# A fused cross-attention and two-expert block on eight cores: packed inputs, smaller weight chunks, token-stationary gate/up and a new order of calls

## The chip, the cores and the metric

The kernel runs on all 8 cores of one Trainium2 chip. Each core works on 4 of 32 sequences (256 tokens) with its own copy of the weights, and no core talks to another. The metric is the device time of the slowest core in microseconds.

## The reference, cut to what matters

```python
# layer 0, per sequence of 64 tokens; D = 256, ctx has 128 columns
memory_proj = memory @ W_mem.T                                  # 64 x 256
attn = softmax(x @ memory_proj.T / sqrt(D))
memory_context = attn @ memory_proj
gate = sigmoid(concat([x, memory_context]) @ W_gate.T + b_gate)
x = rmsnorm(x + gate * memory_context) * norm_w
# layer 1, vm picks per token one of two experts v / l
xn = rms_norm(x, ln_in_w)
q, k, v = where(vm, xn @ v_qkv, xn @ l_qkv)                     # 16 heads of 16, rotary on q and k
x = x + where(vm, ctx @ v_dense, ctx @ l_dense)                 # ctx: causal attention
ci = rms_norm(x, ln_post_cross_w)                               # cross attention, 16 heads of 8
x = x + softmax(ci @ cq_w, enc @ ck) @ cv @ cdense_w
mi = rms_norm(x, ln_post_attn_w)                                # MLP, inner width 688
x = x + where(vm, silu(mi @ v_gate) * (mi @ v_up) @ v_down,
                  silu(mi @ l_gate) * (mi @ l_up) @ l_down)
```

All values are fp32. The kernel gets its precision in the large products from a split into a high and a low part in the fp32r format: a*b is ah*bh + ah*bl + al*bh, three products.

## The kernel before, in words

A core has two tiles of 128 tokens (t = 0, 1), each two sequences. Everything is written by hand: each engine has one list of calls, executed in that order, and semaphores tie the lists together. The eight PSUM banks are SC(t,0), SC(t,1), G(t) and H(t). Expert choice needs no branch: each token's row is multiplied by two 0/1 diagonals (`diag`), so that the transposed input has one copy per expert, and the products of both experts are added up in one PSUM group.

**Opening.** PE starts with 12 products on zeros (`keep_warm`), then forms the memory scores in plain fp32 (`xw`: W_mem and x transposed), the softmax of layer 0 (`softmax0` on DVE), the gate (`gate_x`, the product GM of W_mem with the gate weights, `context_gate`) and the fused row `f`. SP issues the loads in order: xw, cx, fixed, pos, w_l0, mask, ln, trig_tab, b_gate, two qkv chunks, x_tok, norm0, w_late, ln_mlp, and then chunks 2 to 9 through a ring of three stage slots of 1536 columns.

**Weights.** There are 10 chunks: two qkv (1536 columns), dense (1024), four gate/up (1392), two down (1280) and a rest. Each lands in a slot of `stage`, is rounded to `hi` by ACT (`split_chunk`, line 246; chunk 0 by DVE), and its remainder `lo` is taken by POOL (`split_lo`, line 724; DVE shares chunks 0 and 1). A slot is loaded again when its `lo` is done.

**Attention.** `qkv_high`, `qkv_low` and `qkv_values` make q, k, v of a tile; DVE applies the rotation (`rotary`) and spreads k over `kblk` (`k_out`). `scores` fills two banks in 32-row strips; the second pair of strips waits for the first because both pairs share the banks (`strip_mm`). Then, for each half c: DVE takes the maximum (L588) and subtracts it (L590, `less_top`) into `sm`, ACT takes the exponential in place (L328), PE transposes four blocks (L938), ACT copies them back, PE multiplies by v (`values`). DVE normalises (`context`), PE applies `dense`. The cross attention (`cross_scores`, `probs(t, 1, c)`, `cross_dense`) has the same form. Both tiles go through a stage one right after the other, before the next stage begins.

**MLP.** Weights are stationary and 256 tokens move:

```python
for k in range(KD):
    for e in range(E):
        mm(o, gu_hi[:, k, e, w], t_hi[:, k, e, :], u + k + e == 0, False)
        mm(o, gu_lo[:, k, e, w], t_hi[:, k, e, :], False, False)
```

A unit n of 128 inner columns takes 24 such products (the sixth, of 48 columns, takes 12 for gate and up together), so that h comes out with inner columns on partitions, ready to be the stationary operand of `down`. It starts when both tiles' inputs are ready. ACT does the tanh (L379) and rounds h, DVE multiplies (L643, L647), POOL takes h_lo (L745). `down(0)` has 6 units of 3 products of 512 columns; `down(1)` does the two experts one after the other in 256 columns each. Then DVE adds the residual (`result`, L492) and SP stores the tile.

`mm` is line 790 and the transposes have lines of their own (826, 898, 904, 938, 962, 980, 992). ACT's copy is line 246 whatever it copies.

Of the kernel before, what the change touches and what calls it, by code (L numbers as in the profile page):

```python
# [12 lines left out]
I32 = mybir.dt.int32  # L13
# [17 lines left out]
UP_LEFT = 64  # L31
UNITS = FULL + 1
EPS = 1e-6
MASKED = -1e30
VB, CVB = 2 * HD + 2, 2 * CHD + 2
GU = FULL * 2 * P + UP_LEFT + LEFT
QKV = 3 * D
STAGE = 2 * QKV
RING = 3
HALF = FULL * 2 * D // 2  # L40
EPS_COL = D


def build_program(nc, a, out):
    with ExitStack() as ctx:  # L45
# [11 lines left out]
        gu_hi, gu_lo = sb("gu_hi", [P, KD, E, GU], F32R), sb("gu_lo", [P, KD, E, GU], F32R)  # L57
        down_hi, down_lo = sb("down_hi", [P, UNITS, E * D], F32R), sb("down_lo", [P, UNITS, E * D], F32R)
        stage = sb("stage", [P, RING, STAGE])
        w_late = sb("w_late", [P, 2 * C + KD * C + D])  # L60
# [3 lines left out]
        with (nc.sbuf_tensor("xw", [P, KD * C + KD * TOK], F32) as xw,  # L64
              nc.sbuf_tensor("cx", [P, TOK + 2 * C], F32) as cx,
              nc.sbuf_tensor("w_l0", [P, KD * D + KD * D + 2 * D], F32) as w_l0,
# [3 lines left out]
              nc.sbuf_tensor("x_tok", [P, NT, D], F32) as x_tok):  # L70
            pass
        HB = 3
        hb = sb("hb", [P, HB, TOK])
        h_hi, h_lo = sb("h_hi", [P, UNITS, TOK], F32R), sb("h_lo", [P, UNITS, TOK], F32R)
        up_left = sb("up_left", [LEFT, TOK])
# [22 lines left out]
        fixed = sb("fixed", [P, P + S + 8])  # L98
        ident, causal, consts = fixed[:, 0:P], fixed[:, P:P + S], fixed[:, P + S:P + S + 8]
        ident_r, causal_r = sb("ident_r", [P, P], F32R), sb("causal_r", [P, S], F32R)  # L100
        ln = sb("ln", [P, 3, KD])
        qkv_scale = sb("qkv_scale", [P, KD])
        norm0, ln_mlp = sb("norm0", [P, D]), sb("ln_mlp", [P, D])
        b_row, ones_row = sb("b_row", [1, D]), sb("ones_row", [1, P])
        mask_in = sb("mask_in", [P, 2, NT], I32)
        mask_is1, pick, pick_half = sb("mask_is1", [P, 2, NT]), sb("pick", [P, E, NT]), sb("pick_half", [P, E, NT])
        pos_i, pos_f, pos_neg = sb("pos_i", [S, S], I32), sb("pos_f", [S, S]), sb("pos_neg", [S, S])
        onehot = sb("onehot", [S, 2, S])
        trig_tab = sb("trig_tab", [S, 2 * HD])
        trig, trig_s = sb("trig", [P, 2, HD]), sb("trig_s", [P, NT, 2, HD])  # L110
        top0, sum0 = sb("top0", [P, NT]), sb("sum0", [P, 2, NT])
        top = sb("top", [P, NT, 2, 8])
# [10 lines left out]
        w_gate_x = w_l0[:, KD * D:2 * KD * D]  # L123
        w_ctx = w_l0[:, 2 * KD * D:]
        at_cq, at_cdense = 2 * C, 2 * C + KD * C
        w_ckv, w_cq = w_late[:, 0:2 * C], w_late[:, at_cq:at_cdense]
        w_cdense = w_late[:, at_cdense:]
# [11 lines left out]
        def unit_bank(n):  # L139
            return SC(n // 2 % NT, n % 2)  # L140


        SC0, P0T, GM_CK, TRIG_CV, Q0 = SC(0, 0), SC(0, 1), SC(1, 0), SC(1, 1), H(1)
# [28 lines left out]
        xtok_in, raw_in = sem("xtok_in"), sems("raw_in", RING)
# [1049 lines left out]
```

## Time and profile before

| what | us |
|---|---|
| median of 3 runs (102.84 to 112.2) | 103.08 |
| the profiled execution | 103.64 |
| its span, slowest core (core 1) | 101.9 |
| outside the span | 1.74 |
| spans of the eight cores | 98.5 to 101.9 |
| busy in the span: PE / DVE / ACT / POOL | 88.0 / 44.6 / 45.5 / 40.2 |

The span runs from the first to the last instruction of a core. "Busy" of PE counts overlapping products once. The clock column is the granted clock of TensorE as a share of 2.4 GHz, 0.50 being 1.2 GHz.

### The profile page before, as it was taken

Reading aid. Unit: us, or ns where it says so; the run is one execution under the profiler, and the core shown is the slowest. Engines: PE = TensorE matmul, PEld = TensorE weight load, DVE = VectorE, ACT = ScalarE, POOL = GpSimd, SP = SyncE. Lnnn points to the kernel's source line nnn. Section 1 sums busy time; section 2 is a strip of 40 time slices with the busy share of each in tenths; the row PEclk is TensorE's granted clock in tenths of the full one; section 3 lists DMA queues with packets and bytes.
Section 4 is the critical chain, followed back from the end, with each engine's and each line's share of the span. In section 5 each row is a group of like instructions: output and inputs, shape, how many; then the busy total and the mean of one; then the engine's idle time right before and its main releaser. Section 6 shows DMA issues by size and latency. Waiting matters only on the chain.

```text
span 101.9 us, 1712 instructions; the slowest of 8 cores (98.5 to 101.9 us)
## 1 busy us (share of the span) xinstructions
PE 88.0 (86%) x668; PEld 70.5 (69%) x668; DVE 44.6 (44%) x111; ACT 45.5 (45%) x106; POOL 40.2 (39%) x40
## 2 busy tenths in 40 slices
PE   5890199989999997999775899899899999999990
PEld 5660165546789974788553657788699999985870
DVE  1004376007551949995264079424913332260311
ACT  5030030118599949997748537935601222241000
POOL 6000148002874735899697966002100221152000
PEclk9998555555799999999999999999999999999999
DMA  1849999560061080065771000000000000000101
GB/s 22 282 78 279 321 319 350 142 238 0 0 208 79 11 245 31 0 199 154 211 211 65 0 6 0 0 0 6 0 0 0 0 0 6 0 0 0 52 0 52
DMA packets 3257, 9.08 MB, mean 89 GB/s; under 512 B 769, under 2 KB 1410, under 8 KB 3250
## 3 DMA queue, kind: packets, MB, share of 16 engines
q1 hardware_dynamic: 3250, 8.98, 29.0%
q8 instruction: 5, 0.08, 0.3%
q14 instruction: 2, 0.02, 0.1%
HBM read 8.72 MB, written 0.26 MB: 88 GB/s over the span
## 4 chain that ended last, share of the span: by engine, by line
PE 55%; DMA 13%; ACT 10%; POOL 9%; SPq 3%; issue 3%; DVE 3%; POOLq 1%; DVEq 0%; ACTq 0%
PE ps L790 53%; DMA trig_tab<-in_trig_tab 8%; POOL gu_lo L724 6%; DMA stage<-in_w_down 5%; ACT gu_hi L246 2%; ACT down_hi L246 2%; POOL down_lo L724 1%; ACT vblk L246 1%; PE ps L938 1%; ACT res L246 1%; POOLq L45 1%; ACT sm L328 1%; POOL h_lo L745 1%; DVE sm L590 1%; DVE top L588 1%
## 5 line engine op out<-in xcount | busy, mean ns | idle before, releaser
L724 POOL TENSOR_TENSOR gu_lo<-stage,gu_hi 128x1392 fp32r<-128x1392 f32 x4 | 12.7, 3178 | 4.0 <-ACT gu_hi L246 4.0
L790 PE MATMUL ps<-idle 128*128 128x256 f32 x63 | 12.7, 333 | 1.2 <-DVE idle L660 1.2
L745 POOL TENSOR_TENSOR h_lo<-hb,h_hi 128x256 fp32r<-128x256 f32 (+1 forms) x6 | 4.4, 736 | 16.9 <-ACT h_hi L246 16.9
L790 PEld LDWEIGHTS ps<-idle 128*128 128x128 f32 x63 | 10.0, 218 | 1.6 <-DVE idle L660 1.2
L790 PE MATMUL ps<-t_hi,gu_hi 128*128 128x256 f32 (+1 forms) x44 | 10.7, 281 | 0.0
L790 PE MATMUL ps<-t_hi,gu_lo 128*128 128x256 f32 (+1 forms) x44 | 10.6, 281 | 0.0
L790 PEld LDWEIGHTS ps<-t_hi,gu_hi 128*128 128x128 f32 (+1 forms) x44 | 8.3, 188 | 0.0
L790 PEld LDWEIGHTS ps<-t_hi,gu_lo 128*128 128x128 f32 (+1 forms) x44 | 8.2, 187 | 0.0
L724 POOL TENSOR_TENSOR down_lo<-stage,down_hi 128x1280 fp32r<-128x1280 f32 (+1 forms) x3 | 7.1, 2365 | 2.3 <-ACT down_hi L246 2.3
L724 POOL TENSOR_TENSOR qkv_lo<-stage,qkv_hi 128x384 fp32r<-128x384 f32 x2 | 4.3, 2166 | 8.7 <-ACT qkv_hi L246 6.9
L643 DVE SCALAR_TENSOR_TENSOR hb<-hb,ps 128x256 f32<-128x256 f32 (+1 forms) x6 | 2.5, 420 | 11.9 <-ACT hb L379 11.9
L379 ACT ACTIVATE hb<-ps 128x256 f32<-128x256 f32 (+1 forms) x6 | 2.3, 383 | 12.1 <-PE ps L790 12.1
L588 DVE TENSOR_REDUCE top<-ps 128x8 f32<-128x512 f32 x8 | 5.4, 680 | 3.5 <-PE ps L790 3.5
L790 PE MATMUL ps<-down_hi,h_hi 128*128 128x256 f32 (+3 forms) x18 | 6.3, 348 | 0.1
L790 PE MATMUL ps<-t_lo,gu_hi 128*128 128x256 f32 (+1 forms) x44 | 6.2, 280 | 0.0
L790 PE MATMUL ps<-w_l,xw 128*128 128x256 f32 x12 | 6.1, 661 | 0.0
L729 POOL TENSOR_TENSOR rms<-mean_sq,minus_half 128x1 f32<-128x1 f32 x6 | 3.3, 549 | 6.9 <-ACT vblk L358 6.9
L790 PE MATMUL ps<-qkv_hi,t_hi 128*128 128x512 f32 (+1 forms) x16 | 5.7, 359 | 0.0
L790 PE MATMUL ps<-down_lo,h_hi 128*128 128x256 f32 (+3 forms) x18 | 5.7, 318 | 0.0
L790 PE MATMUL ps<-down_hi,h_lo 128*128 128x256 f32 (+3 forms) x18 | 5.7, 317 | 0.0
L590 DVE TENSOR_TENSOR sm<-ps,top 128x512 f32<-128x512 f32 x8 | 5.5, 691 | 0.3
L790 PEld LDWEIGHTS ps<-t_lo,gu_hi 128*128 128x128 f32 (+1 forms) x44 | 5.6, 187 | 0.0
(164 smaller groups left out, 195.9 us busy)
## 6 DMA issues: line engine op xcount, KB each, us to landing
stage<-in_w_gu SPq DMA_DIRECT2D x4, 696.0 KB, 5.0
stage<-in_w_qkv SPq DMA_DIRECT2D x2, 768.0 KB, 9.8
stage<-in_w_down SPq DMA_DIRECT2D x2, 640.0 KB, 5.3
w_l<-in_w_l SPq DMA_DIRECT2D x1, 640.0 KB, 8.9
stage<-in_w_dense SPq DMA_DIRECT2D x1, 512.0 KB, 10.6
xw<-in_xw SPq DMA_DIRECT2D x1, 384.0 KB, 3.7
w_late<-in_w_late SPq DMA_DIRECT2D x1, 384.0 KB, 10.4
cx<-in_cx SPq DMA_DIRECT2D x1, 256.0 KB, 4.2
```

Of the source, the lines that this page charges most:

```text
L45: with ExitStack() as ctx:
L246: return act.activation(out_, in_, ACT.Copy, scale=scale)
L328: act.activation(x, x, ACT.Exp, scale=float(HD) ** -0.5 if k == 0 else rms[:, 2, t:t + 1]).then_inc(exp_r[k], 1)
L379: act.activation(hb[r, n % HB, :], ps[r, unit_bank(n), 0:TOK], ACT.Tanh, scale=0.5).then_inc(th_r, 1)
L588: dve.tensor_reduce(highest, src, AX_X, ALU.max).then_inc(top_r[k], 1)
L590: dve.tensor_tensor(to, src, highest.unsqueeze(2).to_broadcast([P, 8, S]), ALU.subtract).then_inc(low_r[k], 1)
L643: dve.scalar_tensor_tensor(out=h, in0=h, scalar=1.0, in1=bank[:, 0:TOK], op0=ALU.add, op1=ALU.mult).then_inc(tg_r, 1)
L724: pool.tensor_tensor(lo[:, cols], stage[0:rows, n % RING, cols], f32(hi[:, cols]), ALU.subtract).then_inc(w_lo_r[n % RING], 1)
L729: pool.tensor_tensor(rms[:, n, t:t + 1], mean_sq[:, n, t:t + 1], minus_half[:, :], ALU.pow).then_inc(rms_r[n], 1)
L745: pool.tensor_tensor(h_lo[r, n, :], hb[r, n % HB, :], f32(h_hi[r, n, :]), ALU.subtract).then_inc(h_lo_r, 1)
L790: return pe.matmul(o, lhs, rhs, start=start, stop=stop, skip_group_check=True)
L938: last = pe.transpose(ps[:, SC(t, c), i * P:(i + 1) * P], sm[:, t, c, i * P:(i + 1) * P], ident)
```

## The change

- **Loads.** Ten small loads are packed into three: `gxf` (the x part of the gate weights, identity, masks, ln, rotation table, positions, types; 818 columns) comes second, `xn` holds x_tok and norm0, `w_late` also ln_mlp. `w_l0` loses the x part. Only b_gate remains small.
- **Chunks.** 15 chunks of at most 1024 columns in a ring of five slots. Four qkv chunks (768), dense (1024), six gate/up (1024, 1024, 704 columns, for k = 0 and 1), three down, one rest. `lo` of chunks 0 to 3 goes to DVE, all others to POOL, in a written order that alternates with the norms: 5, 4, 6, 8, root(2,0), 9, 10, 13, root(2,1), 7, root(3,0), 14, 11, root(3,1), 12. `diag` moves from POOL to ACT.
- **Scores.** The four strips have a bank each (SC, SC, G, H), so the wait between pairs is gone. DVE takes only the maximum; PE subtracts it with a product of minus identity, and ACT's exponential reads PSUM.
- **MLP.** Tokens are stationary and up to 512 gate/up columns move; one tile at a time, in three parts. h comes out with tokens on partitions and is turned by PE (`turn_h`); its low part is DVE's (`h_low`). The last unit of `down(1)` lies twice, in the two row halves, and its six products alternate between halves and banks.
- **Order.** The two tiles' stages are interleaved on PE: `gate_up(0, 0)` stands before `cross_dense(1)`. Idle products: 63 before, 31 after. The residual of the cross attention is added by DVE and no longer by PE. The gate's bias is two fp32r products instead of two fp32 ones.

```diff
-RING = 3
+RING = 5
-STAGE = 2 * QKV
+STAGE = 8 * P
+PARTS = tuple(min(WIDE, INNER - at) for at in range(0, INNER, WIDE))   # WIDE = 256
...
             sp.dma_start(xw[:, :], a["xw"]).then_inc(xw_in, 16)
+            sp.dma_start(gxf[:, :], a["gxf"]).then_inc(gxf_in, 16)
             sp.dma_start(cx[:, :], a["cx"]).then_inc(cx_in, 16)
             sp.dma_start(b_row[:, :], a["b_gate"]).then_inc(b_in, 16)
+            sp.dma_start(w_l0[:, 0:KD * D + D], a["w_gate_m"]).then_inc(gate_m_in, 16)
+            load_chunk(1)
             load_chunk(0)
+            sp.dma_start(xn[:, :], a["xn"]).then_inc(xn_in, 16)
+            load_chunk(2)
+            load_chunk(3)
+            load_chunk(4)
             sp.dma_start(w_late[:, :], a["w_late"]).then_inc(late_in, 16)
+            # then chunks 5 6 8 7 9 10 13 11 14 12
...
+            def less_top(t, k, c):                       # PE
+                pe.wait_ge(top_r[k], 2 * t + c + 1)
+                for j in range(2):
+                    last = mm(ps[:, strip_bank(t, 2 * c + j), 0:2 * P], minus_r[:, :],
+                              top[:, t, c, 4 * j:4 * j + 4].unsqueeze(2).to_broadcast([P, 4, S]), False, True)
+                last.then_inc(low_r[k], 1)
...
             def probs(t, k, c):                          # ACT
-                act.activation(x, x, ACT.Exp, scale=...)
+                act.activation(sm[:, t, c, :].rearrange("p (j n) -> p j n", j=2), half_banks(t, c), ACT.Exp, scale=...)
...
+            def gate_up(t, j):
+                pe.wait_ge(mit_hi_r, t + 1)
+                o = ps[:, part_bank(t, j), 0:2 * PARTS[j]]
+                for k in range(KD):
+                    n = GU_CHUNK + KD * j + k
+                    pe.wait_ge(w_lo_r[n % RING], turn(n))
+                    for e in range(E):
+                        mm(o, t_hi[:, k, e, tile(t)], gu_part(gu_hi, j, k, e), k + e == 0, False)
+                        mm(o, t_hi[:, k, e, tile(t)], gu_part(gu_lo, j, k, e), False, False)
+                pe.wait_ge(mit_lo_r, t + 1)
+                for k in range(KD):
+                    for e in range(E):
+                        last = mm(o, t_lo[:, k, e, tile(t)], gu_part(gu_hi, j, k, e), False, k + e == KD + E - 2)
+                last.then_inc(gu_mm, 1)
+            def turn_h(t, j):
+                pe.wait_ge(h_r, part_count(t, j))
+                for n in blocks_of(j):
+                    at = (n - 2 * j) * P
+                    if n < FULL:
+                        last = pe.transpose(ps[:, turned_bank(t, j), at:at + P], h[:, t, n * P:n * P + P], ident)
+                        continue
+                    for r in (slice(0, HALF), slice(HALF, P)):
+                        last = mm(ps[r, turned_bank(t, j), at:at + P], h[:, t, INNER - HALF:INNER], ident)
+                last.then_inc(ht_mm, 1)
...
+                def left_units():                        # in down(1)
+                    terms = [(h_hi, down_hi), (h_hi, down_lo), (h_lo, down_hi)]
+                    for i, (lhs, rhs) in enumerate(terms):
+                        for e, bank in enumerate((H(t), G(t))):
+                            r = slice(HALF * e, HALF * e + HALF)
+                            mm(ps[:, bank, 0:D], lhs[r, FULL, tile(t)], rhs[r, FULL, e * D:(e + 1) * D], ...)
```

PE's list after the change, from the opening's products to the end (repeated idle products left out):

```python
q0_product(); gate_x(1,0); gate_x(0,0); scores0(); gate_x(1,1); gate_x(0,1); gm_product(); probs0_t()
gate_bias(0); attend0(); gate_bias(1); trig_product(); context_gate(0); context_gate(1)
fused_t(0); fused_t(1); qkv_high(0,0); qkv_high(1,0); qkv_high(0,1); qkv_low(0); qkv_values(0)
qkv_high(1,1); keys_t(0); qkv_low(1); queries_t(0); qkv_values(1); mask(0); scores(0); mask(1)
queries_t(1); less_top(0,0,0); keys_t(1); less_top(0,0,1); probs_t(0,0,0); scores(1); probs_t(0,0,1)
values(0,0,0); less_top(1,0,0); values(0,0,1); less_top(1,0,1); ctx_kv(); context_t(0); probs_t(1,0,0)
dense(0); probs_t(1,0,1); values(1,0,0); cross_input_t(0); values(1,0,1); cross_q(0); context_t(1)
cross_scores(0); dense(1); less_top(0,1,0); less_top(0,1,1); probs_t(0,1,0); cross_input_t(1)
probs_t(0,1,1); values(0,1,0); cross_q(1); values(0,1,1); cross_scores(1); cross_context_t(0)
less_top(1,1,0); cross_dense(0); less_top(1,1,1); probs_t(1,1,0); probs_t(1,1,1); values(1,1,0)
values(1,1,1); mlp_input_t(0); cross_context_t(1); gate_up(0,0); cross_dense(1); gate_up(0,1)
turn_h(0,0); mlp_input_t(1); gate_up(0,2); turn_h(0,1); gate_up(1,0); turn_h(0,2); gate_up(1,1)
turn_h(1,0); gate_up(1,2); turn_h(1,1); down(0); turn_h(1,2); down(1)
```

## Rows read from the trace of the kernel before

**Rows 1.** Busy by stretch, core 1: PE, PEld, DVE, ACT, POOL (x), clock, DMA share, GB/s.
```profile
0.70:26.10 25.40, 19.32 (x59) 12.71 (x60) 8.64 (x28) 5.89 (x14) 6.69 (x10) 0.67 0.66 204
26.10:37.80 11.70, 11.70 (x68) 10.30 (x67) 6.01 (x17) 9.55 (x29) 7.04 (x10) 0.98 0.35 108
37.80:56.40 18.60, 15.03 (x186) 11.29 (x184) 12.34 (x29) 15.52 (x28) 15.02 (x5) 1.00 0.43 125
56.40:72.30 15.90, 15.18 (x162) 11.53 (x162) 8.37 (x19) 8.86 (x23) 6.81 (x7) 1.00 0.01 2
72.30:99.20 26.90, 26.72 (x197) 24.67 (x197) 8.78 (x18) 5.71 (x15) 4.41 (x6) 1.00 0.02 5
```

**Rows 2.** PE's instructions in order of time, opening, core 1 (start, us).
```profile
4.49 1.86 PE L790 MATMUL ps<-xw 128*128 128x256 f32 x4 [0.40 <-DMA xw<-in_xw]
12.25 0.60 PE L790 MATMUL ps<-trig_tab,onehot 64*128 64x32 f32 x2 [4.54 <-DMA trig_tab<-in_trig_tab]
15.94 2.08 PE L790 MATMUL ps<-w_l,xw 128*128 128x256 f32 x4
26.12 1.21 PE L790 MATMUL ps<-diag,f 128*128 128x256 f32 x4
28.99 1.03 PE L790 MATMUL ps<-diag,f 128*128 128x256 f32 x4
```

**Rows 3.** Busy time of PE in four stretches of core 3 (x), clock.
```profile
9.00:11.00 2.00, 1.74 (x6) 0.70 1.00 369
11.00:15.00 4.00, 4.00 (x10) 0.50 0.87 226
15.00:20.00 5.00, 4.55 (x14) 0.50 0.98 271
26.00:29.00 3.00, 3.00 (x21) 1.00 0.34 134
```

**Rows 4.** A load with its time to landing; PE's stretch of core 1 with GB/s.
```profile
xw<-in_xw SPq DMA_DIRECT2D x1, 384.0 KB, 3.7
...
11.00:12.00 1.00, 0.00 (x0) 0.50 0.97 326
```

**Rows 5.** Instructions in order of time, from the scores on, core 1.
```profile
38.32 1.47 PE L790 MATMUL ps<-kblk,q_t 32*64 32x128 f32 x32
43.56 0.66 PE L938 MATMUL ps<-fixed,sm 128*128 128x128 f32 x4
54.79 1.27 ACT L246 ACTIVATE down_hi<-stage 128x1280 fp32r<-128x1280 f32 x1 [0.44 <-DMA stage<-in_w_down]
56.39 0.71 PE L790 MATMUL ps<-x_t,w_late 128*128 128x128 f32 x4 [1.59 <-ACT x_t L246]
```

**Rows 6.** Groups of instructions by shape: busy us, mean ns.
```profile
L588 DVE TENSOR_REDUCE top<-ps 128x8 f32<-128x512 f32 x8 | 5.4, 680 | 3.5 <-PE ps L790 3.5
L590 DVE TENSOR_TENSOR sm<-ps,top 128x512 f32<-128x512 f32 x8 | 5.5, 691 | 0.3
L246 ACT ACTIVATE sm<-ps 128x512 f32<-128x512 f32 x8 | 4.7, 585 | 1.2 <-PE ps L938 1.2
L246 ACT ACTIVATE dense_hi<-stage 128x1024 fp32r<-128x1024 f32 x1 | 1.1, 1061 | 0.0
L485 DVE TENSOR_TENSOR qkv_lo<-stage,qkv_hi 128x1152 fp32r<-128x1152 f32 x2 | 2.7, 1358 | 0.1
L724 POOL TENSOR_TENSOR dense_lo<-stage,dense_hi 128x1024 fp32r<-128x1024 f32 x1 | 2.4, 2406 | 2.1 <-ACT dense_hi L246 2.1
```

**Rows 7.** Instructions in order of time, MLP and end, core 1.
```profile
73.82 0.35 PE L790 MATMUL ps<-t_hi,gu_hi 128*128 128x256 f32 x1
89.40 0.40 PE L790 MATMUL ps<-down_hi,h_hi 128*128 128x512 f32 x1
92.60 0.39 PE L790 MATMUL ps<-down_hi,h_lo 128*128 128x512 f32 x1
99.22 0.48 DVE L492 SCALAR_TENSOR_TENSOR y<-ps,pick_half,res 128x256 f32<-128x256 f32 x1 [2.04 <-PE ps L790]
```

More of the change, by code:

```diff
@@ L250, in split_chunk @@
                 _, rows, cols, hi, _ = chunks[n]
[L251 to L252 removed]
+                act.wait_ge(raw_in[n % RING], 16 * turn(n))
+                copy(hi, stage[0:rows, n % RING, 0:cols]).then_inc(w_hi_r[n % RING], 1)
             def squares(n, t):
@@ new lines, in split_h @@
+            def split_h(t, j):
+                act.wait_ge(ht_mm, part_count(t, j))
+                hi, _, turned = turned_parts(t, j)
+                copy(hi, turned).then_inc(h_hi_r, 1)
+            act.preload_act_table(ACT.Exp)
+            mask_tables()
+            q0_out()
+            bias_high()
+            exp0()
+            gm_out()
+            p0_t_out()
+            split_chunk(1)
+            am_out(0)
+            diagonals(0)
+            trig_out()
+            am_out(1)
@@ new lines, in gm_product, with trig_product, gate_x @@
+            def gm_product():
+                pe.wait_ge(gate_m_in, 16)
+                for k in range(KD):
+                    last = mm(ps[:, GM, 0:D], w_mem[:, k * C:(k + 1) * C], w_gate_m[:, k * D:(k + 1) * D], k == 0, k == KD - 1)
+                last.then_inc(gm_mm, 1)
+            def trig_product():
+                pe.wait_ge(pos_done, 5)
+                mm(ps[:, TRIG, 0:2 * HD], onehot[:, :, :], trig_tab).then_inc(trig_mm, 1)
+            def gate_x(t, k):
+                pe.wait_ge(gxf_in, 16)
@@ L1075, in _ @@
+            trig_product()
             context_gate(0)
-            gate_x(1)
             context_gate(1)
+            warm_gate()
+            warm_gate()
+            warm_gate()
+            warm_gate()
+            warm_gate()
+            warm_gate()
             fused_t(0)
-            ctx_kv()
+            fused_t(1)
             qkv_high(0, 0)
-            fused_t(1)
+            qkv_high(1, 0)
             qkv_high(0, 1)
+            qkv_low(0)
             qkv_values(0)
-            qkv_low(0)
@@ L1141, in _ @@
+            turn_h(0, 0)
             mlp_input_t(1)
-            keep_warm(5, SC(0, 0))
-            for n in range(UNITS):
-                gate_up(n)
-            for t in range(NT):
-                down(t)
+            gate_up(0, 2)
+            turn_h(0, 1)
+            gate_up(1, 0)
+            turn_h(0, 2)
+            gate_up(1, 1)
+            turn_h(1, 0)
+            gate_up(1, 2)
+            turn_h(1, 1)
+            down(0)
+            turn_h(1, 2)
+            down(1)
 def kernel(**inputs):
```

869 lines of the change are left out of this document (470 added, 399 removed).

## The prediction

> **What bounds the kernel now.** I read the busy time by stretch first, then PE's instructions in order of time, then the chain of waits. The stretches [rows 1] show two kernels in one. From 72.3 us PE is never idle (26.7 of 26.9 us): the MLP is bound by columns through the array. Before that no engine is full, and each stage ends on a hand-over. In the opening PE counts as busy for 19.3 of 25.4 us only because it runs at 1.2 GHz: two fp32 products of 256 columns (four records) take 2.08 us there and 1.03 at the full clock [rows 2]. PE stood idle for 4.54 us until trig_tab landed, a small load behind large ones. The clock then stayed at 0.50 for over ten us, on core 3 too, where PE was busy for all of 11 to 15 us [rows 3]: plain fp32 work after a pause does not soon bring it back. From 37.8 to 56.4 us ACT has 15.5 of 18.6 us of work and PE waits for it: x2_t comes 1.6 us late since ACT stands at a chunk in its list whose load has not landed [rows 1, 5]. I take four stages, by start times: to the first fused_t 26.12, to scores(0) 38.32, to the first gate/up product 73.82, to PE's last product 99.1; then a tail of 2.8 [rows 2, 5, 7].
>
> **Opening: 26.1 becomes 15.6.** trig_tab and positions leave the path: they come in gxf, second in the queue. xw took 3.7 us to land; the queue then moves about 0.33 MB/us [rows 4]. xw, gxf and cx are 1.07 MB, so cx should land near 6.4 us, the gate weights (1.47 MB) near 7.6, chunk 1 at 8.8, chunk 0 at 10, xn at 11.2, chunk 3 at 13.7. PE's 15 idle products and q0 end at 6.5 (1.86 us, rows 2, still at half clock); two gate_x, then scores0 end at 8.7. DVE's softmax (five small operations of 0.3, an exponential on ACT, and four operations on the types now placed between) gives p0 at 11.1. The transpose and its copy end at 11.9. Here ACT's list has split_chunk(1), 0.8, ahead of am_out(0), then diagonals(0), 0.6, ahead of am_out(1); context_gate(0) starts at 13.05 and context_gate(1) at 14.1. fuse(0) stands on DVE behind the two lo parts of chunks 1 and 0 (1.358 us for 1152 columns [rows 6], 0.9 each) and ends at 15.5. gate_x, GM and the bias lie under the softmax at no cost; without that cover they cost about 2 us.
>
> **To scores(0): 12.2 becomes 11.8.** The product list is the same (some 8.5 us of PE for both tiles). It now waits for lo of chunk 3, fourth on DVE behind fuse, split_hi(3) and weigh: 19.7. Then qkv_low(0), the rotation after trig_scale(0) at 21.8 (ACT has chunk 4 ahead of it), queries at 25.7, qkv_values(1) to 27.1, scores(0) at 27.4. The move of chunk 2 and 3 to DVE costs DVE 1.8 us and lies beside PE's products. POOL's list is 9600 columns at 2.35 ns [rows 6], 22.5 us, over 45 us: it is idle between chunk 8 (33) and root(2,0) (41), since the list holds root ahead of chunk 9. Nobody needs chunk 9 before 60.
>
> **To the first gate/up product: 35.5 becomes 28.5.** Per half tile the subtraction (0.69 on DVE) goes; DVE keeps 0.68 for the maximum, and PE adds two products of 256 columns, 0.23 us of array and about 0.4 to the hand-over [rows 6]. No row shows an exponential from two banks; I take the copy from PSUM, 0.585, against the 0.62 to 0.72 in place; 0 to 0.15 either way per piece, eight pieces. scores was 1.47 with two pairs in turn [rows 5]; with four banks between 0.7 (both pairs at once) and 1.47; I take 0.8, nearer to the half. What matters more is the interleaving: tile 1's attention lies under tile 0's dense and cross products. Walked along the lists: values(0,0,1) ends at 33.7, dense(0) at 37.7, x2(0) at 38.8; ck_blocks (1.6) and chunk 10 on ACT hold back tile 1's probabilities, values(1,0,1) ends at 40.6; cross_scores(0) at 42.9, dense(1) 44.3, cross_scores(1) 49.7, exp(1,1,1) 52.2, values(1,1,1) 54.8, mlp_input_t(0) 55.8, first gate/up product 55.9. The check is ACT: between 26.1 and 72.3 it has 33.9 us of work in 46.2 [rows 1]; the list of these stages stays almost the same (the part of tile 1 that goes behind gate/up is about 2.5, chunk 2 and `diag` add 2). So ACT has 33.5 us in the 40.3 from 15.6 to 55.9, 83% against 73%. It can't end before 49; with the old share it would end at 61.5. My value lies between, since the old 1.6 us stall behind a load goes: chunk 13 waits for a slot free at 33, and is asked for at 42.4. Where it goes, ck_blocks is late next.
>
> **MLP: 25.3 becomes 26.4.** 132 products of 256 columns took 15.58 us, 0.118 each; 512 columns take 0.229 (14 steps from 89.40 to 92.60) [rows 7]. So 48 of 512 and 24 of 352 columns are 11.0 + 3.8 = 14.8: only 0.8 gained, as the rate is by columns. turn_h adds ten transposes, at 0.66 for four [rows 5] 1.3 in all, and two pairs of fp32 products, 0.5. down was 9.7, with about a microsecond of starts around the short unit: 18 products of 512 columns are 4.1, 30 of 256 are 3.6, and the last unit of tile 1 is 0.4 if its two row halves run side by side and 0.7 if they don't; with a start at each group 8.4. Moved behind gate_up(0,0) are cross_dense(1), a transpose and mlp_input_t(1), 1.4. Sum 14.8 + 1.8 + 8.4 + 1.4 = 26.4. The last three are no gain and no loss in themselves: tile 1's input now comes while PE has tile 0's products; without that cover the path would carry tile 1's norm, some 3 us. ACT and DVE per part: 0.8 and 1.3 against 2.8 of PE, hidden. POOL is done with chunk 7 at 52.6, needed at 59. On SP the load of chunk 12 waits for that slot, with nothing behind it but the stores; it lands near 57, ACT rounds it after tanh(0,2), and POOL is done at 69, needed at 75. If POOL were 6 us later, PE would wait for both.
>
> **Sum.** 15.6 + 11.8 + 28.5 + 26.4 + 2.8 = 85.1. My walk lets an engine start when its releaser ends; rows show 0.02 to 0.17 us between, and some twenty hand-overs between 15 and 56 us are on the path: +1.6. Span 86.7, and 1.74 outside it: 88.5 us. The profiled execution of before is 0.56 above the median; I don't correct for it.
>
> PE becomes denser on all cores at once, and a lower clock under load is a thing to look for. In 26.9 us of full PE the granted clock of before is 1.00 [rows 1], the level of 2.4 GHz. The Trainium skill ("TensorE: Matmul & The Clock Gate", Part 1, Seeing it yourself) says that once three cores of a die run dense matmuls the whole die goes to 13/16 of its clock. By that page the MLP of before would already show 0.81, so on this kernel's data the trace disagrees. Were it to set in now, an estimate by that page is 50 us of PE work times 0.23, half of it on the path, +5.7.
>
> **Rivals.**
> (A) *The clock falls in the opening again.* For: core 3 fell at about 10 us, soon after a pause of 2 us, and stayed at 0.50 with PE busy [rows 3]; the new list has small fp32 products with gaps from 8.7 to 15. Against: no gap above 1 us. Price: context_gate twice 0.9, fused_t twice 0.5, the first qkv_high products 0.5 to 1, so 3.5: 92.0. The slowest of eight cores decides.
> (B) *In-order lists.* ACT at 83% leaves 6.8 us; a chunk copy (1.06 [rows 6]) at the head of the list when PE waits, five times: +5, 93.5. For: ck_blocks and chunks 10, 9, 13, 7 stand between copies PE needs. Against: each is before a result that is late anyway.
> (C) *A lower clock under load*, in the stretches that now have PE full. Against: 1.00 throughout the MLP [rows 1]. By rows its price lies between nothing and that of D; I set 94.
> (D) *Slower than before.* Half as many idle products; if PE's pauses in the cross attention (as the 1.59 us one, which left the clock at 1.00 [rows 1, 5]) reached the 4.5 us of the opening, MLP would start at 1.2 GHz. It decides only if the clock stays there through gate/up and down: 26.4 us more, 115. Dense fp32r work brought it back within 2 us in before (0.98 in the stretch from 26.1 [rows 1]), so this is unlikely.
> (E) *The scores don't overlap and PSUM reads are slow*: 2 x 0.7 + 8 x 0.15 = 2.6: 91.1; it is inside the range.
>
> **How the numbers follow.** Forecast with its small errors (85.5 to 91) 0.55; A 0.2; B 0.15; C 0.03; D 0.02; 0.05 for ACT better packed than I walked, 83 to 85. The range of 85 to 94.5 takes in A, B and E and most of C. A difference below 2% can't be told from none here; all but D are over 8% faster: faster 0.97, same 0.01, slower 0.02.
>
> **What the profile would show.** fused_t near 15.6 and the clock 1.00 from 6 us on (A: 0.50 somewhere from 9 to 17). scores(0) near 27.5. First gate/up product at 56 to 58, ACT busy by 80% or more between 16 and 56 (B: PE idle for ACT's copies, over 5 us in all). Gate/up products 0.229 apart, PE full from there on, last product near 83.5; left pairs side by side. I am wrong if loads land later than 0.33 MB/us gives, since chunk 3 is needed at 17, or if the subtraction by PE costs more than the 0.69 it replaces.

## The result and the profile after

The changed kernel takes 85.78 us (median of 4, 85.5 to 86.31) against 103.22 us (median of 4) on the same chip: a ratio of 0.8326, 95% interval 0.8268 to 0.8385. Forecast were 88.5 us and a range of 85.0 to 94.5. Some executions of either kernel take about ten per cent longer, with one or two cores at a mean clock of 0.82 to 0.83 (112.48 us of the kernel before, 97.45 in run 6); the ratios leave them out. The profiled execution took 85.92 us, with a span of 84.1 on the slowest core, 1.8 us outside it.

The stretches of the slowest core, core 6, cut at the same events as in the prediction: first fused_t, scores(0), first gate/up product, last product. Columns: PE, PEld, DVE, ACT, POOL busy us (x), clock, DMA share, GB/s.
```profile
0.70:16.38 15.68, 13.93 (x69) 10.80 (x69) 6.89 (x29) 7.39 (x21) 1.75 (x4) 1.00 0.88 261
16.38:27.67 11.29, 11.29 (x65) 9.71 (x65) 10.16 (x27) 9.47 (x25) 8.13 (x10) 1.00 0.67 224
27.67:54.12 26.45, 24.82 (x330) 19.23 (x329) 14.88 (x37) 21.25 (x48) 14.19 (x11) 1.00 0.29 88
54.12:81.50 27.38, 27.31 (x151) 22.39 (x150) 10.49 (x26) 7.74 (x19) 5.77 (x4) 1.00 0.02 6
81.50:84.10 2.60, 0.00 (x0) 0.00 (x0) 0.48 (x1) 0.00 (x0) 0.00 (x0) 1.00 0.14 50
```
Against [rows 1], [rows 2] and [rows 7] by stage: opening 26.1 to 16.4, then 12.2 to 11.3, 35.5 to 26.45, the MLP 25.3 to 27.3, tail 2.8 to 2.7. So two stages give 18.8 us, and the MLP costs 2 more: the turns of h (1.74) and tile 1's last input products (0.8) are new in it, and `down` is 0.6 shorter. The granted clock is 1.00 in every stretch; before it was 0.67 in the first. Durations agree from 7 us on: four fp32 records of 256 columns take 1.03 us at 9.3 us, while the first such product, at 4.5 us, took 1.91 and so still ran at half speed. In the attention stage PE is busy for 94%, where two stretches of 34.5 us [rows 1] had it at 81 and 95%.

Busy counts the idle products too. Before, 47 of them lay in the attention stage. This is that stretch with the idle products alone (PE, PEld and DVE busy, then clock, DMA share, GB/s):
```profile
38.32:73.82 35.50, 8.57 (x47) 6.60 (x47) 0.00 (x0) 1.00 0.22 63
```
The 8.57 us is PE's busy time in idle products alone. At 0.118 us apart they take some 5.5 us (an estimate) of the 31.2 busy in these 35.5 us, which leaves 25.7 of real work, or 72%. After, six are left, and 24.1 of 26.45 us are real work, 91%. PE's real work fell by only 1.6 us. The rest of the 9 us gained was time in which PE waited or ran idle products. How much of it the idle products cost by themselves in the kernel before, no run shows.

The page of the profile shows the same, in its line of busy time and in the chain by engine.
```profile
PE 77.3 (92%) x610; PEld 62.1 (74%) x610; DVE 42.9 (51%) x117; ACT 45.8 (54%) x111; POOL 30.0 (36%) x31
...
PE 70%; DMA 12%; DVE 7%; ACT 3%; SPq 3%; issue 2%; DVEq 0%
```
PE's instructions at the cuts, core 6 (start, us; what ended an idle time in brackets). They answer to [rows 2], [rows 5] and [rows 7].
```profile
16.38 1.99 PE L888 MATMUL ps<-diag,f 128*128 128x256 f32 x8 [1.19 <-DVE f L565]
...
27.67 0.69 PE L888 MATMUL ps<-kblk,q_t 32*64 32x128 f32 x32
...
54.12 0.51 PE L888 MATMUL ps<-gu_hi,t_hi 128*128 128x512 f32 x1
54.46 0.39 PE L888 MATMUL ps<-gu_lo,t_hi 128*128 128x512 f32 x1
54.69 0.40 PE L888 MATMUL ps<-gu_hi,t_hi 128*128 128x512 f32 x1
...
78.86 0.38 PE L888 MATMUL ps<-down_hi,h_hi 64*128 64x256 f32 x2
79.08 0.28 PE L888 MATMUL ps<-down_lo,h_hi 64*128 64x256 f32 x2
...
79.40 0.39 PE L888 MATMUL ps<-down_hi,h_hi 128*128 128x256 f32 x1
```
The score call fell from 1.47 to 0.69 us: four strips at once. Gate/up products follow one another at 0.234 us. The "x2" rows of down are the row halves, two products in the time of one.

The opening, DVE on the same core:
```profile
13.23 0.56 DVE L553 CAST qkv_hi<-stage 128x768 fp32r<-128x768 f32 x1 [2.63 <-DMA stage<-in_w_qkv]
13.71 1.82 DVE L559 TENSOR_TENSOR qkv_lo<-stage,qkv_hi 128x768 fp32r<-128x768 f32 x2
15.45 0.42 DVE L632 SCALAR_TENSOR_TENSOR f<-f,ps 128x256 f32<-128x256 f32 x1
```
Chunk 0 landed at 13.2 us and not at 10. DVE had waited 2.63 us for it, and fuse(0) stood behind its two parts. From fused_t on all eight cores go alike: 11.28 to 11.30 us to scores(0) and 26.43 to 26.46 from there to gate/up. What makes one core slower than another is when its first fused_t starts (15.16 to 16.38).

### The profile page after: what moved, and what is told of

Same layout as the page of the kernel before. It is cut to its first block, busy times and chain, and to the rows that moved or that the text cites. A ratio compares the mean times of both kernels' runs of the same rounds, so it can differ in the third digit from the quotient of the medians.

```text
span 84.1 us, 1599 instructions; the slowest of 8 cores (83.0 to 84.1 us)
## 1 busy us (share of the span) xinstructions
PE 77.3 (92%) x610; PEld 62.1 (74%) x610; DVE 42.9 (51%) x117; ACT 45.8 (54%) x111; POOL 30.0 (36%) x31
## 4 chain that ended last, share of the span: by engine, by line
PE 70%; DMA 12%; DVE 7%; ACT 3%; SPq 3%; issue 2%; DVEq 0%
PE ps L888 62%; DMA stage<-in_w_qkv 12%; PE ps L1095 4%; ACT sm L409 2%; DVE qkv_lo L559 2%; DVE top L677 2%; PE ps L1190 1%; PE ps L1121 1%; PE ps L1139 1%; DVE qkv_hi L553 1%; DVE inv L685 1%; DVE ctx_n L689 1%; ACT sm L291 1%; DVE y L565 1%; DVE f L565 1%
## 5 line engine op out<-in xcount | busy, mean ns | idle before, releaser
L829 POOL TENSOR_TENSOR gu_lo<-stage,gu_hi 128x1024 fp32r<-128x1024 f32 (+1 forms) x6 | 12.8, 2148 | 0.8 <-ACT gu_hi L291 0.8
L833 POOL TENSOR_TENSOR rms<-mean_sq,minus_half 128x1 f32<-128x1 f32 x6 | 3.3, 558 | 21.4 <-ACT sm L306 10.4
L829 POOL TENSOR_TENSOR down_lo<-stage,down_hi 128x512 fp32r<-128x512 f32 (+1 forms) x4 | 7.3, 1830 | 7.4 <-ACT down_hi L291 7.4
L888 PE MATMUL ps<-gu_hi,t_hi 128*128 128x512 f32 (+1 forms) x24 | 9.5, 396 | 0.0
L888 PE MATMUL ps<-gu_lo,t_hi 128*128 128x512 f32 (+1 forms) x24 | 8.9, 372 | 0.0
L888 PE MATMUL ps<-gu_hi,t_lo 128*128 128x512 f32 (+1 forms) x24 | 6.0, 371 | 0.0
L677 DVE TENSOR_REDUCE top<-ps 128x8 fp32r<-128x512 f32 x8 | 5.1, 685 | 1.5 <-PE ps L888 1.5
L1095 PE MATMUL ps<-gxf,sm 128*128 128x128 f32 x32 | 5.1, 281 | 0.8 <-ACT sm L409 0.6
L291 ACT ACTIVATE gu_hi<-stage 128x1024 fp32r<-128x1024 f32 (+1 forms) x6 | 5.7, 974 | 0.0
L888 PE MATMUL ps<-qkv_lo,t_hi 128*128 128x512 f32 (+1 forms) x16 | 5.4, 338 | 0.0
L291 ACT ACTIVATE sm<-ps 128x512 f32<-128x512 f32 x8 | 4.7, 602 | 0.8 <-PE ps L1095 0.6
## 6 DMA issues: line engine op xcount, KB each, us to landing
stage<-in_w_qkv SPq DMA_DIRECT2D x4, 384.0 KB, 10.4
stage<-in_w_dense SPq DMA_DIRECT2D x1, 512.0 KB, 11.8
```

The costliest lines, as they stand in the source:

```text
L291: return act.activation(out_, in_, ACT.Copy, scale=scale)
L677: dve.tensor_reduce(top[:, t, c, :].rearrange("p (j g) -> p j g", j=2), half_banks(t, c).rearrange("p j (g s) -> p j g s", s=S), AX_X, ALU ...
L829: pool.tensor_tensor(lo, stage[0:rows, n % RING, 0:cols], f32(hi), ALU.subtract).then_inc(w_lo_r[n % RING], 1)
L833: pool.tensor_tensor(rms[:, n, t:t + 1], mean_sq[:, n, t:t + 1], minus_half[:, :], ALU.pow).then_inc(rms_r[n], 1)
L888: return pe.matmul(o, lhs, rhs, start=start, stop=stop, skip_group_check=True)
L1095: last = pe.transpose(ps[:, SC(t, c), i * P:(i + 1) * P], sm[:, t, c, i * P:(i + 1) * P], ident)
```

## The experiments

All were timed in three rounds beside the kernel before. Where nothing else is said the edit is to the changed kernel, and its 85.78 us is what to compare with.

**1. The thirteen idle products among the opening's real ones left out** (the first twelve stay).
```
-            warm_start()     (seven times)
-            warm_gate()      (six times)
```


> The changed kernel (85.8 us) without the 13 idle products of the opening that follow the first twelve (three ahead of q0, four behind it, six behind the gate). Theory K (the idle products keep the clock up in the opening): the granted clock falls to 0.50 somewhere between 9 and 17 us as it did before the change, the fp32 products there take twice as long, 88 to 90 us. Theory L (the opening is now dense enough by itself, since the loads come in time): the clock stays at 1.00 and the time is within 0.5 us of 85.8, since in the trace the opening waits for chunk 0 and not for PE.

Measured: 86.18 us, ratio 0.8349 [0.8288, 0.841]; no difference from the changed kernel that these runs can show. fused_t started at 15.4 to 16.0 us, on every core after a wait for DVE's f (0.53 to 1.05).

**2. No idle product anywhere** (31 fewer).

> The changed kernel without any of its 31 idle products. Theory K (they hold the clock): the clock starts low, falls in the opening and perhaps in the cross attention, 89 to 93 us. Theory L (real work holds it): q0 is at 1.2 GHz as it is anyway, the six in the attention take 0.7 us from PE's list, 85 to 86.5 us.

Measured: 87.26 us, 0.8482 [0.8418, 0.8547]. PE in order of time, core 0:
```profile
4.66 2.04 PE L888 MATMUL ps<-xw 128*128 128x256 f32 x4 [4.66 <-DMA xw<-in_xw]
6.50 2.01 PE L888 MATMUL ps<-gxf,xw 128*128 128x256 f32 x4
...
10.37 1.03 PE L888 MATMUL ps<-w_l,xw 128*128 128x256 f32 x4
...
27.20 0.69 PE L888 MATMUL ps<-kblk,q_t 32*64 32x128 f32 x32
...
53.65 0.50 PE L888 MATMUL ps<-gu_hi,t_hi 128*128 128x512 f32 x1
```
Four fp32 records take 2.04 us until 9 and 1.03 from 10.4: PE starts at 1.2 GHz and real work alone brings it up. So the new order keeps the clock by itself. The medians differ by 1.5 us, the profiled executions (86.44 and 85.92) by 0.5, which is the later fused_t (15.4 to 16.7); where the other microsecond went is open.

The attention stage says more. Six idle products, 0.7 us of PE, are gone from it, and it takes 26.45 us as before (27.20 to 53.65; 26.44 to 26.47 on all eight cores). Where they stood PE would have waited for another engine anyway. So the stage is not bound by PE's work alone, nearly full as PE is: hand-overs between the engines still have a part in its length.

**3. The kernel before, with its small loads ahead.** It tests whether order alone, without packing, gives the opening its gain.
```
             sp.dma_start(xw ...)
+            sp.dma_start(trig_tab ...); pos; mask; ln      (moved up)
             sp.dma_start(cx ...)
```


> The kernel before (103.2 us) with only its small loads (trig_tab, pos, mask, ln) issued right behind xw. Theory (a small load late in the queue opened the pause and the pause dropped the clock): PE's pause of 4.5 us shrinks to under 2, fused_t starts 3 to 6 us sooner, 97 to 100 us; if the clock stays at 1.00 through the opening, 6 us or more. Rival (the small transfers of a few bytes a row are slow themselves and delay cx and the gate weights): 102 to 104 us.

Measured: 102.31 us, 0.9947 [0.9913, 0.998]. PE, core 0:
```profile
9.31 0.69 PE L790 MATMUL ps<-cx,q 128*64 128x64 f32 x8 [2.90 <-ACT q L246]
...
14.38 2.08 PE L790 MATMUL ps<-w_l,xw 128*128 128x256 f32 x4
```
and the stretch it lies in:
```profile
12.00:16.00 4.00, 4.00 (x10) 2.34 (x9) 2.82 (x5) 0.38 (x1) 1.73 (x1) 1.00 0.92 273
```
The 4.54 us wait [rows 2] goes and a 2.90 us one comes, for q. ACT has the copy of q behind two that need `fixed`, in order of time:
```profile
8.53 0.31 ACT L246 ACTIVATE ident_r<-fixed 128x128 fp32r<-128x128 f32 x1 [6.52 <-DMA fixed<-in_fixed]
...
8.89 0.36 ACT L246 ACTIVATE q<-ps 128x256 f32<-128x256 f32 x1
```
`fixed` was issued at 1.62 us before and is issued at 3.94 now, as each of the four small loads holds SP's queue for 0.4 to 0.6 us, however few its bytes; it lands three microseconds later. The first fused_t starts at 23.1 to 24.5 (22.7 to 26.1 in the kernel before). The products still take 2.08, half speed. So the wait for trig_tab was not what cost the opening: moving the small loads is worth half a per cent. The rest of the opening's gain came with the packed loads, the new list and the full clock together; no run takes them apart. The row of the stretch says 1.00 while the durations say 1.2 GHz: see the last section.

**4. x loaded and fused ahead of chunk 0.** An attempt at a faster kernel.
```
             load_chunk(1)
+            sp.dma_start(xn ...)
             load_chunk(0)
-            sp.dma_start(xn ...)
 DVE:  split_lo(1), split_hi(0), fuse(0), split_lo(0), fuse(1)
```


> A version meant to be faster: the changed kernel with xn loaded ahead of chunk 0, and on DVE split_lo(1) ahead of split_hi(0) and fuse(0) ahead of split_lo(0). Theory (the opening waits on chunk 0 through DVE's list): fused_t starts at about 15.0 in place of 15.2 to 16.4, the first qkv product 1 to 1.5 us sooner, and with PE full behind it 84.3 to 85.2 us. Rival (the next late thing is chunk 3, loaded last): no gain, 85.6 to 86.

Measured: 86.34 us, 0.8416 [0.8372, 0.846]; not faster. DVE, core 0:
```profile
14.59 0.56 DVE L553 CAST qkv_hi<-stage 128x768 fp32r<-128x768 f32 x1 [1.56 <-DMA stage<-in_w_qkv]
```
x came earlier, chunk 0 later, and fuse(0) still stood behind its cast. The first fused_t did start a little sooner (14.8 to 16.0 for 15.2 to 16.4), but tile 1's transposes came at 16.4 to 17.7, later than in the changed kernel, and from fused_t to scores(0) it took 12.0 to 12.1 us instead of 11.3. What was won was lost there.

**5. The gate's memory weights not loaded.**
```
-            sp.dma_start(w_l0[:, 0:KD * D + D], a["w_gate_m"]) ...
+            pool.memset(w_l0[:, 0:KD * D + D], 0.0) ...
```


> The changed kernel without the load of the gate's memory weights (384 KB): GpSimd fills that tile with zeros instead, so the memory part of the gate is computed from zeros; every other instruction is as it was. At the 284 to 299 GB/s measured in the opening 384 KB are 1.3 us. Theory L (the loads alone set the first transpose of the fused input): both chunks of the qkv weights and x land 1.3 us sooner, the first such product starts at 13.9 to 14.6 instead of 15.2 to 16.4 us, and TensorE's work behind it follows, 84.3 to 85.1 us. Rival E (engines' lists, the casts and the softmax on VectorE above all, take over at once): the start moves by under 0.5 us, 85.5 to 86.2 us.

Measured: 85.97 us (85.18, 85.39, 86.54, 87.0), 0.8321 [0.8229, 0.8412], no difference that so wide a spread can show. DVE and then PE, core 6:
```profile
11.93 0.56 DVE L552 CAST qkv_hi<-stage 128x768 fp32r<-128x768 f32 x1 [1.03 <-DMA stage<-in_w_qkv]
...
14.39 0.42 DVE L631 SCALAR_TENSOR_TENSOR f<-f,ps 128x256 f32<-128x256 f32 x1 [0.16 <-ACT f L359]
```
```profile
12.81 1.98 PE L888 MATMUL ps<-w_l,am 128*128 128x512 f32 x4
14.23 1.27 PE L888 MATMUL ps<-idle 128*128 128x256 f32 x6
15.34 1.98 PE L888 MATMUL ps<-diag,f 128*128 128x256 f32 x8
```
Chunk 0 landed 1.3 us sooner (11.9 for 13.2), as 384 KB at that rate should give. But fused_t waits for nothing now: it stands behind context_gate and six idle products (14.7 to 15.7 us over the cores, none with a wait). Rival E has the median, by PE's list rather than VectorE's; theory L's start (13.9 to 14.6) was missed by up to a microsecond. In the profiled execution (85.18) the slowest core did begin 0.7 us sooner, and the time is 0.7 less. The loads set the opening on the slower cores of the changed kernel, and PE's own list is under a microsecond behind them. On its cores 0, 3 and 7 that list already decides (15.16 to 15.26 us, no wait). Easing one alone (runs 1, 4, 5) shows no gain; both at once was not tried.

**6. Scores by pairs of strips.**
```
+                for c in range(2):
+                    if c: pe.wait_ge(s_mm[0], 2 * t + 1)
                     for m in range(2):
-                    for j in range(4):
+                        for j in (2 * c, 2 * c + 1):
```
and the same in cross_scores.

> The changed kernel, four banks, but PE waits for the first pair of strips before the second, as before the change. Each of the four score calls should go from 0.69 us back to about 1.4. Theory of PE as the bound: 4 x 0.7 = 2.8 us slower, less what the first half's maximum can start sooner, so 87.5 to 88.6. Rival (the scores are covered by ACT and DVE): under 1 us.

Measured: 88.46 us, 0.8543 [0.8483, 0.8604], 2.7 more. The two calls of core 6:
```profile
27.36 1.42 PE L888 MATMUL ps<-kblk,q_t 32*64 32x128 f32 x32
...
31.22 1.42 PE L888 MATMUL ps<-kblk,q_t 32*64 32x128 f32 x32
...
56.15 0.50 PE L888 MATMUL ps<-gu_hi,t_hi 128*128 128x512 f32 x1
```
Four calls at 0.73 more are 2.9 us of PE; the attention stage takes 28.79 us (27.36 to 56.15) for 26.45, 2.3 more. So the four banks are worth 2.3 of the 9 us of this stage. It does not show that PE bounds the stage: a score call stands on the chain of hand-overs, since the maxima wait for it, and lengthens the stage there as well. Run 2, where less work on PE gave nothing, speaks against PE as the only bound.

**7. The subtraction on VectorE again**, from the four-bank scores.
```
+                dve.tensor_tensor(sm[...], half_banks(t, c), top ... , ALU.subtract)
-            less_top(t, k, c)        (eight times, on PE)
```


> The changed kernel with the subtraction of the maximum back on DVE (into sm, exponential in place), four banks kept; PE loses 16 products of 256 columns. Theory of the chain (each piece is 0.69 on DVE against about 0.4 over PE, and DVE's list is in the way): 1 to 2.5 us slower, 87 to 88.3. Theory of PE as the bound from 16 us on (24.8 of 26.5 us busy): PE gets 1.9 us back and the time is the same or up to 1 us less.

Measured: 94.79 us (93.15 to 96.34), 0.9065 [0.8958, 0.9172]: 9 us more by the median, 7.4 to 10.6 over the executions. Both theories missed it. PE, core 0, and its stretches:
```profile
30.19 0.66 PE L1100 MATMUL ps<-gxf,sm 128*128 128x128 f32 x4 [1.31 <-ACT sm L409]
31.54 0.47 PE L893 MATMUL ps<-causal_r,ident_r 128*128 128x256 f32 x2 [0.69 <-DVE kblk L672]
...
32.56 1.12 PE L1100 MATMUL ps<-gxf,sm 128*128 128x128 f32 x4
```
```profile
28.00:32.00 4.00, 2.00 (x23) 1.42 (x21) 3.27 (x5) 2.48 (x6) 4.00 (x2) 1.00 0.55 180
32.00:36.00 4.00, 3.84 (x70) 3.23 (x70) 3.05 (x6) 2.56 (x7) 0.08 (x1) 0.57 0.60 195
36.00:40.00 4.00, 4.00 (x16) 3.56 (x16) 1.70 (x7) 2.44 (x8) 0.00 (x0) 0.58 0.02 6
```
Two waits, 2 us together, left PE busy for half of the stretch from 28 to 32. Then the clock falls to 0.50 until 39 us, and four transposes take 1.12 where they took 0.66. It happened a second time at 49 us, after waits of 0.80 and 0.82, and lasted until 63. In two of the executions without a profile core 2 kept a clock of 1.00 and had a span of 85.8 us, 2 to 3 more than the 83.0 to 84.1 of the changed kernel; the cores beside it, at 0.87 to 0.96, had 88.9 to 94.5. So the subtraction on DVE costs 2 to 3 us by its waits, and the clock the rest.

**8. The same, with idle products in the waits.**
```
             keys_t(1)
+            keep_warm(11, SC(1, 1))
             probs_t(0, 0, 0)
+            keep_warm(4, SC(1, 1))
 ... and keep_warm(7, ..), keep_warm(6, ..) around probs_t(0, 1, 0)
```
The first fifteen overwrite the causal mask that stood in one bank for tile 1, so a quarter of its self-attention weights is computed without it.

> The changed kernel with the two products that take the row maxima off done as a subtraction on VectorE, as in the run that took 94.79 us, and now 28 idle products of 256 columns put into TensorE's waits: 11 and 4 around the first transposes of weights of tile 0 in self-attention, 7 and 6 around those in cross-attention. No wait of real work is taken away. Theory C (most of the 9 us was not waiting: after the waits the granted clock fell to 1.2 GHz twice, and the work behind them took twice as long): the clock stays at 1.00, and what is left is the waits themselves and the idle products that overshoot, 88 to 90.5 us. Rival W (VectorE's added work makes every later step late, and the low clock only stretched work that would have waited anyway): the idle products change nothing, 93.5 to 95.5 us.

Measured: 91.8 us (91.37 to 92.15), 0.893 [0.8832, 0.9029]: between the two expectations. Core 0, then core 3:
```profile
28.00:32.00 4.00, 3.77 (x57) 3.09 (x55) 2.73 (x5) 2.53 (x5) 3.80 (x2) 1.00 0.54 180
...
48.00:52.00 4.00, 2.89 (x40) 1.75 (x39) 2.99 (x7) 2.62 (x6) 2.54 (x2) 0.95 0.00 0
...
56.00:60.00 4.00, 4.00 (x19) 3.47 (x17) 1.31 (x4) 1.82 (x3) 1.72 (x2) 0.50 0.00 0
```
```profile
56.00:60.00 4.00, 4.00 (x18) 3.27 (x18) 0.84 (x2) 1.61 (x3) 2.87 (x2) 1.00 0.01 4
```
The fall at 32 us is gone, with no work made ready sooner. A wait of 0.74 us at 51, where I had put nothing, stands ahead of one on most cores. Core 3 kept 1.00 there and had a span of 86.1 us, core 0 fell for ten microseconds and had 89.6, with the same instructions: this fall is worth 3.5 us. On core 4 it was shorter (mean clock 0.98, span 87.1). Core 3 takes 29.48 us for the attention stage instead of 26.45. So the waits and the added idle products are some 3 us of the 9, and the clock is the rest.

**9. No MLP work of tile 0 ahead of tile 1's last input.**
```
             cross_dense(1)
+            mlp_input_t(1)
             gate_up(0, 0)
             gate_up(0, 1)
             turn_h(0, 0)
-            mlp_input_t(1)
```
with ACT's and DVE's lists to match.

> The changed kernel with tile 1's cross_dense and mlp_input ahead of gate_up(0, 0), and ACT's and DVE's lists to match. Theory (tile 0's products cover tile 1's norm): PE stands idle for 2 to 3 us before the MLP, 88 to 89 us. Rival (PE was to pay for it anyway, in starts between the products): less than 1 us.

Measured: 92.95 us, 0.8983 [0.893, 0.9035], 7.2 more, which neither expectation has. This kernel was run a second time to see whether that repeats:

> As the run that took 92.95 us (the MLP of tile 0 only behind the last of tile 1's attention), which is here run once more under another name, with nothing changed. It shows how far that time repeats: 92.5 to 93.4 us, with a wait of some 4 us for mi_hi of tile 1 and the granted clock at 0.50 behind it. A time under 92 would say that the fall of the clock there comes in some executions only.

Measured: 92.76 us, 0.9011 [0.8925, 0.9096], with the same wait (3.96) on core 0. PE and POOL of the first run, core 0:
```profile
58.50 0.80 PE L888 MATMUL ps<-diag,mi_hi 128*128 128x256 f32 x2 [3.95 <-ACT mi_hi L291]
...
59.61 0.63 PE L888 MATMUL ps<-gu_hi,t_hi 128*128 128x512 f32 x1
60.04 0.63 PE L888 MATMUL ps<-gu_lo,t_hi 128*128 128x512 f32 x1
```
```profile
54.81 2.34 POOL L829 TENSOR_TENSOR down_lo<-stage,down_hi 128x1024 fp32r<-128x1024 f32 x1 [0.93 <-ACT down_hi L291]
57.11 0.73 POOL L833 TENSOR_TENSOR rms<-mean_sq,minus_half 128x1 f32<-128x1 f32 x1
```
The input waits for a root that stands behind a lo part of 2.34 us in POOL's list. DVE's norm product, slowed beside that same lo part (last section), ended at 57.43, only 0.4 us before the root: the lo part delays the input on two ways. After the wait gate/up products are 0.427 us apart.

**10. The same, with 32 idle products in that wait.**
```
             cross_dense(1)
+            keep_warm(32, SC(0, 0))
             mlp_input_t(1)
```


> As the run that took 92.95 us (the MLP of tile 0 only behind the last of tile 1's attention), with 32 idle products of 256 columns (0.118 us apart, 3.8 us) between the cross-dense product and mlp_input_t(1), where TensorE waited 3.95 us for mi_hi. No work is nearer to ready by that. Theory C (of the 7 us, some 4 are the wait and 3 the granted clock that fell behind it): the clock stays at 1.00, gate/up products follow one another at 0.234 us instead of 0.427 from the first on, 89.6 to 90.6 us. Rival W (the wait and the steps behind it are late by themselves; the slow products only filled time in which TensorE would have waited for the split of the weights): 92.3 to 93.2 us.

Measured: 91.29 us, 0.8846 [0.8796, 0.8897]. PE, core 0:
```profile
54.64 4.18 PE L888 MATMUL ps<-idle 128*128 128x256 f32 x32
59.01 0.51 PE L888 MATMUL ps<-diag,mi_hi 128*128 128x256 f32 x2 [0.19 <-ACT mi_hi L291]
...
59.87 0.39 PE L888 MATMUL ps<-gu_hi,t_hi 128*128 128x512 f32 x1
60.10 0.39 PE L888 MATMUL ps<-gu_lo,t_hi 128*128 128x512 f32 x1
```
Gate/up runs at 0.234 from the first product, as theory C has it. The time is above its bound (90.6): the lost cover is larger than the 4 us that theory C gave it, and in the profiled execution (91.93) cores 4 and 7 also began fused_t late, at 17.2 and 17.4. From fused_t to the end of the span, core 0 takes 73.0 us here, 74.2 in the second run of 9 and 67.8 in the changed kernel (core 7: 72.7, 75.3 and 67.8). So of the 7 us, 5 are the lost cover (the wait, and what the input's path takes beside it) and 1.2 to 2.6 the clock behind the wait. That the root is what ends the wait shows in the rows of run 9; a kernel with the root ahead of the lo part was not run.

**11. The left unit of tile 1 without row halves.**

> The changed kernel with the last unit of down(1) for both experts in row half 0, one expert after the other, so that nothing can run side by side. Theory (the halves run at the same time): three products of 256 columns more on PE, 0.35 us slower, 86.1. Rival (they don't gain, their starts cost as much): 85.7 to 85.9.

Measured: 85.92 us, 0.8395 [0.8317, 0.8472]: not to be told apart by time. In the trace the six products take 0.90 us to the next unit, where the pairs take 0.54 (78.86 to 79.40): they do run side by side.

**What no run takes out.** The interleaving of the two tiles in the attention stage, which the prediction calls what matters more, was never undone by itself. Runs 6, 7 and 8 put a price on the score banks (2.3 us) and on the moved subtraction (2 to 3 us at a full clock). The other 4 us or so of the 9 are put down to the interleaving and the idle products left out by argument alone.

## Why the prediction was right, and where it was not

The time (85.78 for 88.5) is inside the range, and the gain comes from where it was forecast: the opening and the attention stage give all of it, at a clock of 1.00. The steps that led there held only in part. Five terms of the sum were off, some up and some down, and that they cancelled in part is luck.

- **Opening, 15.6 forecast; 15.2 to 15.7 on seven cores, 16.4 on the slowest.** The time nearly held, by luck, as the step that gave it did not: chunk 0 landed at 13.2 on core 6 instead of 10. Two rows of core 6, the stretch up to that landing (columns as above) and the load behind chunk 0, with its us to landing:
```profile
0.66:13.20 12.54, 11.94 (x60) 9.69 (x61) 3.78 (x23) 5.28 (x15) 1.75 (x4) 1.00 0.87 253
...
xn<-in_xn SPq DMA_DIRECT2D x1, 384.0 KB, 10.4
```
The rate was only part of it: 253 GB/s over 12.54 us are 3.17 MB, and my walk (0.33 MB/us from 4.4 us on [rows 4]) has 3.3 by then. But the loads up to and with chunk 0 are only 2.25 MB. The other 0.9 MB belong to loads issued behind it. I had let the loads land one after another at the full rate, and in fact those in flight shared it: cx landed at 7.7 us for my 6.4, xn at 14.2 for 11.2. I had written that later loads would make me wrong. They did not cost three microseconds, since in my walk DVE's two parts of the chunks ended at 15, long after the landing; on core 6 they ended at 15.5. Run 5 shows PE's own list close behind.
- **To scores(0), 11.8 forecast, 11.3 measured.** PE is busy for all of it on core 6.
- **Attention, 28.5 forecast, 26.45 measured.** The step that failed is my check by ACT. It had 30.7 us of work between fused_t and gate/up, not 33.5; its share, 81%, was near my 83%. More to the point, I expected PE to stand idle where it waits for ACT. Interleaved, PE is busy for 24.8 of 26.45 us (0.7 of it idle products), and its only wait for ACT of note is 0.56. Yet PE does not bound the stage either: run 2 took work off it and the stage stayed at 26.45. The scores took 0.69 (forecast 0.8). The exponential from two banks took 0.60 in the self-attention and 0.69 in the cross attention (forecast 0.585 for both). I also read PE's 81 and 95% of before as work, where 47 idle products were in it.
- **Allowance for hand-overs, +1.6: nothing.** The measured stages hold whatever the hand-overs cost, and from fused_t to gate/up they come out 2.6 us under my walk without the allowance. That each hand-over now lies under the other tile's products is my reading; no run shows it.
- **MLP, 26.4 forecast, 27.3 measured.** Gate/up 15.65 for 14.8 (15.07 by the spacings of 0.234 and 0.160, and 0.6 for the starts of the groups), down 9.1 for 8.4, turns 1.74 for 1.8, the moved products 0.8 for 1.4. Gate/up and `down` are mis-sized: I took the best spacing of [rows 7] and left out the starts. The turns come near by luck: ten transposes at 0.66 for four are 1.65, and I had written 1.3.
- **Without the cover of the MLP overlap "some 3 us".** Run 10, at a full clock, gives 5; run 9, with the clock's fall, 7.

**Rivals.** A (the clock falls in the opening) did not happen: 1.00 in the record, and by durations too from 7 us on; even without idle products the full clock is reached by 10 us (run 2). B (lists): PE's waits for ACT on core 6 are 0.6 us in all, where B wanted over 5; the list that did hold something was DVE's, behind chunk 0. C: no lower clock under load in the profiled execution; on core 6 it is 1.00 in 27 us of full PE, and the products of 512 columns are 0.234 apart there and 0.427 in run 9 at 1.2 GHz. The 13/16 of the Trainium skill ("TensorE: Matmul & The Clock Gate", Part 1, Seeing it yourself) is not seen in it either. One execution of run 6 (97.45 us) had cores 6 and 7 at a mean of 0.82; only these two of the four cores of their die show it, where the page has the whole die; it has no profile, and its cause stays open. D did not happen in the changed kernel, but its mechanism did in runs 7 and 9: waits of 1.5 to 4 us in all, then 1.2 GHz for 3 to 14 us. I had bounded it by the MLP, where its price is 1.2 to 2.6 us; the larger price was in the attention stage, where it fell twice in run 7. E: the scores overlap, and PSUM is read at 0.60 and 0.69, so it did not happen. It priced two score calls; there are four, and run 6 gives 2.3 us for them.

## What to carry to other kernels

Count what a denser order does twice: the wait that goes, and the clock that stays; in this kernel 2 to 3 us of waits put back cost 9, and idle products in the waits gave a third of that back. Before you read an engine's busy share as work, take its idle products out. Once two tiles are interleaved, ask again what bounds the stage, and test it by taking work off the engine that looks full: here 0.7 us less on PE, at 94% busy, changed the stage by nothing. When you walk loads along a queue, count the later ones in flight too. Two things that end within a microsecond of each other (the loads and PE's list in the opening) can hide each other in an experiment that moves one alone.

## What the runs showed of the hardware

- The granted clock in the record can miss a fall. In run 3 core 0 shows 1.00 from 12 to 16 us, where four fp32 records take 2.08 us, twice the 1.03 they take at 24.4 on the same core. Other cores of that run, at the same durations, show 0.50. The changed kernel's core 6 shows 1.00 at 4.5 us too, where its first product takes 1.91. Durations decide.
- Products of 512 fp32r columns follow one another at 0.234 us, of 352 at 0.160 and of 256 at 0.118, at the full clock.
- Eight products on 32 rows by 64 columns side by side halve a score call against four: 0.69 for 1.42 us (run 6).
- Loads on all eight cores at once move 287 to 310 GB/s per core between 6 and 12 us of the opening, and the loads in flight share it. Issuing one of the first nine holds SP for 0.3 to 0.6 us, 2 KB or 384 KB, so four small loads ahead put the ones behind them off by two.
- DVE's norm product `f<-res,w_late` takes 0.43 us where POOL is idle, and 2.39 in run 9, where POOL's lo part of 2.34 us runs beside it. It ends 0.28 us after the lo part; in the same run another, begun 0.69 us before a lo part's end, takes 0.97 and also ends 0.28 behind it. So DVE made next to no headway until POOL was done. Which part of the chip the two share no run here shows.
